# A 16-head attention over 512 keys: collection copies move from VectorE to ScalarE, their transposes stand later, and a third bank for transposed scores

## The edit

ScalarE makes both copies instead of VectorE. The copy of the sums stands behind the exponential at the step where VectorE had it (r = 2), and the copy of the features nine steps behind it. TensorE transposes the sums two steps after that copy instead of one, and the features at step r = 2 of the batch after the one where it did so before, four steps later. VectorE's reciprocals and normalise move from r = 0 and 1 to r = 2 and 3 of the same batch. Bank 7, unused in this stage until the end, becomes a third bank for transposed scores. Behind the loop the last tile is handled in the same order, with ScalarE making both copies.

```diff
@@ -179,7 +179,7 @@
 
 
 
-        S_BANK, ST_BANK, O_BANK = (0, 1, 2), (3, 4), (5, 6)
+        S_BANK, ST_BANK, O_BANK = (0, 1, 2), (3, 4, 7), (5, 6)
 
         def s1(i, n=1):
             return sm[:, i:i + n]
@@ -711,6 +711,18 @@
             for step in range(VALUES_AHEAD, len(VALUES[2])):
                 context_values(2, step)
 
+            def collect(t):
+
+                act.wait_ge(s["lo_ps"], 4 * t + 4)
+                nc.scalar.copy(osum[:, t % 2, :].rearrange("p (g b q) -> p b g q", g=4, b=4),
+                               PS[:, O_BANK[t % 2], :].rearrange("p (b g q) -> p b g q", g=4, b=4))\
+                    .then_inc(s["lo_cp"], 1)
+
+            def to_features(t):
+
+                act.wait_ge(s["lo_tp"], 2 * t + 2)
+                nc.scalar.copy(qTs[:, tile(t)], PS[:, O_BANK[t % 2], 0:128]).then_inc(s["lo_ev"], 1)
+
             for n in range(R * B + LAG_T):
                 b, r = n // R, n % R
                 i = n - LAG_T
@@ -718,8 +730,14 @@
                     act.wait_ge(s["lt_ps"], i + 1)
                     if i >= 12:
                         act.wait_ge(s["lo_ps"], i // R - 2)
-                    nc.scalar.activation(pt(i), PS[:, ST_BANK[i % 2], :], ACT.Exp, scale=s1(M_ES))\
+                    nc.scalar.activation(pt(i), PS[:, ST_BANK[i % 3], :], ACT.Exp, scale=s1(M_ES))\
                         .then_inc(s["lt_exp"], 1)
+                if i >= 22 and i % 16 == 6:
+                    collect(i // 16 - 1)
+                if i >= 22 and i % 16 == 15:
+                    to_features(i // 16 - 1)
+            collect(T - 1)
+            to_features(T - 1)
             rows_to_features(4)
             self_attention(1)
             rows_to_features(5)
@@ -1163,15 +1181,8 @@
             def clip_transposed(i):
 
                 dve.wait_ge(s["lt_raw"], i + 1)
-                sc = PS[:, ST_BANK[i % 2], :]
+                sc = PS[:, ST_BANK[i % 3], :]
                 V.tensor_scalar(sc, sc, s1(M_LO), s1(M_HI), ALU.max, ALU.min).then_inc(s["lt_clipped"], 1)
-
-            def collect(t):
-
-                dve.wait_ge(s["lo_ps"], 4 * t + 4)
-                V.tensor_copy(osum[:, t % 2, :].rearrange("p (g b q) -> p b g q", g=4, b=4),
-                              PS[:, O_BANK[t % 2], :].rearrange("p (b g q) -> p b g q", g=4, b=4))\
-                    .then_inc(s["lo_cp"], 1)
 
             def by_tokens(t):
 
@@ -1191,11 +1202,6 @@
                     V.tensor_tensor(o[:, :, h], by_tokens(t)[:, :, h, :, HD * h:HD * h + HD],
                                     rd[:, :, h].unsqueeze(3).broadcast_to([128, 2, R, HD]), ALU.mult)\
                         .then_inc(s["lo_norm"], 1)
-
-            def to_features(t):
-
-                dve.wait_ge(s["lo_tp"], 2 * t + 2)
-                V.tensor_copy(qTs[:, tile(t)], PS[:, O_BANK[t % 2], 0:128]).then_inc(s["lo_ev"], 1)
 
             def long_maxima(clipped):
 
@@ -1219,12 +1225,8 @@
                         if clipped and 0 <= R * b + r - LAG_T < R * B:
                             clip_transposed(R * b + r - LAG_T)
                         done = b - COLLECT_LAG
-                        if done >= 3 and done % 4 == 3 and r == 2:
-                            collect(done // 4)
-                        if done >= 3 and done % 4 == 0 and r in (0, 1):
-                            (reciprocals, normalise)[r](done // 4 - 1)
-                        if done >= 3 and done % 4 == 0 and r == 3:
-                            to_features(done // 4 - 1)
+                        if done >= 4 and done % 4 == 0 and r >= 2:
+                            (reciprocals, normalise)[r - 2](done // 4 - 1)
 
             n_links = links[0]
             with dve.If(in_bounds != 0):
@@ -1232,11 +1234,9 @@
             links[0] = n_links
             with dve.If(in_bounds == 0):
                 long_maxima(True)
-            collect(T - 1)
             reciprocals(T - 1)
             normalise(T - 1)
             V.tensor_tensor(diag[:, 0:64], s1(M_NAN, 64), s1(M_NAN, 64), ALU.not_equal).then_inc(s["gm_diag"], 1)
-            to_features(T - 1)
             dve.wait_ge(s["gm_ps"], n_gmax[0] + 1)
             link(V.tensor_reduce(s1(M_V + 1), PS[:, 7, 0:128], AX, ALU.max))
             link(V.tensor_scalar(flags[:, 1:2], s1(M_V + 1), 0.0, None, ALU.is_gt))
@@ -1663,13 +1663,13 @@
 
                 b, r = i // R, i % R
                 pe.wait_ge(s["ls_rows"], b + 1)
-                if i >= 2:
-                    pe.wait_ge(s["lt_exp"], i - 1)
+                if i >= 3:
+                    pe.wait_ge(s["lt_exp"], i - 2)
 
                 def products(p0, p1, start):
 
                     for k in range(4):
-                        last = mm(PS[:, ST_BANK[i % 2], tile(k)], kst[p0:p1, r, 512 * b + 128 * k:512 * b + 128 * k + 128],
+                        last = mm(PS[:, ST_BANK[i % 3], tile(k)], kst[p0:p1, r, 512 * b + 128 * k:512 * b + 128 * k + 128],
                                   qe[p0:p1, r, b, :], start=start and k == 0, skip_group_check=True)
                     return last
 
@@ -1726,9 +1726,9 @@
                         for i in (n - LAG_O, n - LAG_O + 1):
                             outputs(i // 4, i % 4)
                     done = b - COLLECT_LAG
-                    if done >= 3 and done % 4 == 3 and r == 3:
-                        sums_to_tokens(done // 4)
-                    if done >= 3 and done % 4 == 0 and r == 2:
+                    if done >= 4 and done % 4 == 0 and r == 0:
+                        sums_to_tokens(done // 4 - 1)
+                    if done >= 4 and done % 4 == 1 and r == 2:
                         heads_to_features(done // 4 - 1)
 
             with pe.If(in_bounds == 0):
```

## The computation

```python
def _L1_xattn_ref(query, key_value, Wq, bq, Wk, bk, Wv, bv, Wo, bo):
    H, D = 16, 8                      # heads, head size
    q, k, v = ...                     # (16 batches, 16 heads, 32 or 512 rows, 8)
    attn = jnp.einsum('bhqd,bhkd->bhqk', q, k) * D ** -0.5
    attn = jnp.clip(attn, -10000.0, 10000.0)
    attn = jax.nn.softmax(attn, axis=-1)
    attn = jnp.where(jnp.any(jnp.isnan(attn)), 1.0 / Nkv, attn)
    x = jnp.einsum('bhqk,bhkd->bqhd', attn, v).reshape(B, Nq, Cq)
    return x @ Wo + bo
...
x = x + _L1_xattn_ref(_layernorm(x), ctx_768, ...)
```

## Where the time went without the edit

| what | value |
|---|---|
| time, median of 3 (lowest, highest) | 304.24 us (303.93, 304.67) |
| the profiled execution: its own time, its span | 304.37 us, 302.6 us |
| TensorE matmul busy over the span | 241.1 us (80%) |
| VectorE, ScalarE, GpSimd busy | 231.2, 179.8, 75.2 us |
| long attention | from about 202 us to 269 us of the span |
| 206 to 214 us: TensorE busy, granted clock | 6.45 of 8 us, 0.50 |
| 214 to 254 us: TensorE, VectorE, ScalarE busy | 39.1, 35.3, 29.4 of 40 us; clock 0.97 to 1.00 |
| 254 to 266 us: TensorE, VectorE, ScalarE busy | 9.96, 5.01, 7.69 of 12 us; clock 1.00 |
| ScalarE copy of 128x512 float32 out of a bank (line 583) | mean 585 ns, 15 of them |

### Its profile

How to read it: one execution, slowest core, us unless ns; L and a number is a source line. 1 busy time by engine, 2 the same in 40 slices (tenths; PEclk the granted TensorE clock), 3 DMA queues, 4 the chain that set the end, 5 groups by cost and what they waited for, 6 DMA issues and landing times.

```text
span 302.6 us, 8408 instructions
## 1 busy us (share of the span) xinstructions
PE 241.1 (80%) x3397; PEld 160.2 (53%) x3398; DVE 231.2 (76%) x560; ACT 179.8 (59%) x319; POOL 75.2 (25%) x246
## 2 busy tenths in 40 slices
PE   0157878797978888977999998857999999849845
PEld 0112322453634347866787887633676767635733
DVE  4896999897897999675566866597799989176854
ACT  2863989695564675454835680593776767603710
POOL 4022415090000011004000000606565656211001
PEclk9999999799999999999999999995899999977985
DMA  6999943515660297999500000000000000000001
GB/s 164 267 359 210 176 42 1 3 24 95 99 104 4 56 216 158 200 227 394 198 12 2 2 0 4 0 4 0 4 3 4 3 5 2 6 0 0 4 2 35
DMA packets 46016, 23.39 MB, mean 77 GB/s; under 512 B 41861, under 2 KB 43405, under 8 KB 44822
## 3 DMA queue, kind: packets, MB, share of 16 engines
q1 hardware_dynamic: 45975, 22.81, 36.6%
HBM read 16.06 MB, written 4.74 MB: 69 GB/s over the span
## 4 chain that ended last, share of the span: by engine, by line
PE 43%; DVE 38%; ACT 8%; issue 4%; POOL 4%; DMA 1%; POOLq 0%; DVEq 0%; ACTq 0%
PE PS L1269 39%; ACT big L478 4%; DVE big L941 3%; DVE sm L880 3%; DVE sm L817 3%; DVE yq L950 3%; POOL rstd L373 3%; DVE w L1055 2%; DVE sm L1211 2%; DVE sm L1054 2%; PE PS L1397 1%; DVE tern L829 1%; DVE w L1059 1%; DVE bn L743 1%; DMA x<-x_in 1%
## 5 line engine op out<-in xcount | busy, mean ns | idle before, releaser
L1211 DVE TENSOR_REDUCE sm<-PS 128x1 f32<-128x512 f32 x64 | 41.8, 685 | 6.6 <-PE PS L1269 5.9
L373 POOL TENSOR_TENSOR rstd<-veps,mhalf 128x1 f32<-128x1 f32 x24 | 12.6, 552 | 118.9 <-DVE veps L752 118.9
L721 ACT ACTIVATE yq<-PS,sm 128x512 f32<-128x512 f32 x44 | 28.4, 685 | 14.5 <-PE PS L1269 14.5
L1269 PE MATMUL PS<-big,yq 96*128 96x512 f16 x64 | 26.7, 421 | 3.6 <-ACT yq L478 3.3
L478 ACT ACTIVATE big<-PS,cols,sm 128x512 f32<-128x512 f32 (+1 forms) x32 | 27.0, 892 | 2.3 <-PE PS L1269 2.0
L1269 PE MATMUL PS<-yq,big 99*128 99x128 f16 x256 | 26.0, 228 | 1.9 <-POOL yq L435 1.6
L1269 PEld LDWEIGHTS PS<-yq,big 99*128 99x128 f16 x256 | 19.5, 101 | 11.0 <-POOL yq L435 3.4
L1269 PE MATMUL PS<-yq,tern 128*128 128x512 f16 (+1 forms) x48 | 20.1, 419 | 3.2 <-ACT big L478 1.6
L880 DVE TENSOR_REDUCE sm<-big 128x1 f32<-128x512 f32 x32 | 20.2, 680 | 2.4 <-ACT big L478 1.7
L435 POOL COPY yq<-w 3x128 f16<-3x128 f16 x64 | 18.4, 287 | 10.5 <-DVE w L1217 7.4
L1269 PE MATMUL PS<-noff,tern 128*128 128x512 bf16 (+1 forms) x48 | 19.6, 408 | 0.0
(11 more groups left out here) (286 smaller groups left out, 594.1 us busy)
## 6 DMA issues: line engine op xcount, KB each, us to landing
big<-yq SPq DMA_DIRECT2D x24, 256.0 KB, 5.0
cx<-ctx_in SPq DMA_DIRECT2D x8, 384.0 KB, 9.3
yq<-w_mix SPq DMA_DIRECT2D x1, 2304.0 KB, 11.2
w_mix<-w_in SPq DMA_DIRECT2D x1, 2048.0 KB
w_mix<-w_in SPq DMA_DIRECT2D x16, 128.0 KB, 3.0
w<-w_mix SPq DMA_DIRECT2D x1, 2048.0 KB, 8.9
wa<-wa_in SPq DMA_DIRECT2D x1, 1156.0 KB, 17.2
sa<-wx_in SPq DMA_DIRECT2D x1, 768.0 KB, 12.9
```

The lines of the kernel that those rows point to most:

```text
L373: pool.tensor_tensor(rstd[:, t:t + 1], veps[:, t:t + 1], mhalf[:, t:t + 1], ALU.pow)\
L721: nc.scalar.activation(pt(i), PS[:, ST_BANK[i % 2], :], ACT.Exp, scale=s1(M_ES))\
L1211: V.tensor_reduce(s1(M_MX + i % 8), PS[:, S_BANK[i % 3], :], AX, ALU.max, negate=True)\
L1269: return nc.tensor.matmul(o, lhsT, rhs, start=start, stop=stop, **kw)
```

## Measured

Change in run time: -0.75%.

The changed kernel takes 302.51 us (median of 7, 301.62 to 303.64) beside 304.54 us before in the same runs: a ratio of 0.9925, 95% interval 0.9898 to 0.9952. Timed once more in another session it was 303.11 us beside 305.43 us, 0.9912 (0.9880 to 0.9943). By the ratio 0.9925 that is about 2.3 us of the 304.24 us of before. The ratio is drawn from all executions and not from the two medians, which alone give 2.0 us (0.9933). The profiled execution has a span of 301.9 us.

A forecast was written before the change was run, and what follows sets the result against it. TensorE was taken to set the pace, held by waits for VectorE's copy of the sums and for normalise. Gains of 1.2 + 0.6 + 0.3 = 2.1 us gave 302.1 us, range 301.2 to 303.3 us.

The forecast's parts named there:

- The two waits: TensorE's waits for the copy of the sums and for normalise should vanish: 0.6 us each for two tiles, 1.2 us.
- the strongest way to a slower kernel: Moved reciprocals and normalise delay GpSimd's parts and the rows by 0.6 us a tile; about 305.0 us, slower 0.04.
- The other half of that rival: At each tile, ScalarE's copies hold up the exponentials by as much more, 0.6 us; about 305.0 us, slower 0.04.
- The third tile: Without its copy on VectorE ahead of the last maximum, the way to the stage's end starts 0.6 us earlier.
- The end: Last tile: ScalarE's shorter copy, and the features' copy gone from VectorE's queue ahead of the NaN test: 0.3 us together.
- the queue: Last tile: the 0.29 us copy of the features leaves VectorE's queue ahead of the NaN test; put at 0.2 us.
- The third bank: Third bank for transposed scores: not what relieves TensorE, only slack for ScalarE with its extra copy; no gain counted.

## Looking back

### Why the prediction was right

The prediction gave 302.1 us, 2.1 us less than before, in a range of 301.2 to 303.3 us, and said that two waits of TensorE in the middle of the stage and a copy ahead of the last maximum make up the gain. The kernel took 302.51 us beside 304.54 us, a ratio of 0.9925 (0.9898 to 0.9952), or 2.3 us on the 304.24 us that the prediction started from. The trace shows 2.40 us less between VectorE's transpose of the maxima of batch 6 and its first copy_predicated behind the stage; every number below without another source is a part of this stretch.

**Main cause.** Two things of about equal weight. TensorE no longer stands still for the copy of the sums and for normalise, because the transposes that need them come one and four steps later: 1.18 us over the first two tiles. And VectorE's queue is free of copies where the end of the stage hangs on it, ahead of the last maximum (0.69 us, of which 0.60 us come of the engine alone) and ahead of the NaN test (0.33 us). ScalarE's shorter copy and the third bank bring 0.1 us each.

**The two waits, 0.6 us a tile: right.** Measured were 0.61 and 0.57 us. They belong to the later places, not to the engine: with the copies left on VectorE and only the places changed, the tiles gained 0.59 and 0.58 us; with the copies moved to ScalarE and the places left, they lost 0.09 and 0.07 us. In that last kernel VectorE was idle for 1.07 us at the tile, and TensorE had waited for the copy all the same: taking load from an engine gained nothing there, because TensorE's next instruction still needed the result of the short chain.

**The size came out right by luck, through two errors that cancel.** The prediction took 0.6 us a tile from the idle times in front of the two transposes and counted nothing against it. The waits that vanished had cost 0.81 us a tile, by the distances between the starts of TensorE's matmuls (0.26 us at the transposes of the sums, 0.55 us at that of the features), and about 0.2 us a tile came back: the reciprocals, now between two maxima, delay the maxima that GpSimd splits, and TensorE waits for the rows that come of them (0.44 us between scores and transposed scores instead of 0.23 us). With the reciprocals one step earlier, where VectorE has 0.2 us idle, each tile took 0.22 us less; 0.81 less 0.22 us is the 0.6 us that was measured. This is the mechanism that the prediction named as the strongest way to a slower kernel; it acts, at a third of the 0.6 us a tile given there. The other half of that rival, ScalarE's copies holding up the exponentials and TensorE behind them, costs nothing at the tiles: with two banks instead of three the tiles took the same to 0.01 us.

**The third tile, 0.6 us: right.** From the transposed maxima of batch 14 to those of batch 15 it is 3.16 instead of 3.85 us. With only the places changed it stays at 3.76 us, with ScalarE's copies and the places left it is 3.25 us; so 0.60 of the 0.69 us are the engine's, as forecast, and 0.09 us come with the places. The way also runs as forecast: in the changed kernel TensorE waits 0.37 us at this point for the rows that GpSimd writes.

**The end, 0.3 us: mis-sized.** It measured 0.53 us, from VectorE's last transpose of maxima to the first copy_predicated. From the start of the last copy to the first copy_predicated it is 3.20 us (263.03 to 266.23) instead of 3.62 us (264.81 to 268.43): 0.42 us. Some 0.1 us of this is ScalarE's copy, 0.59 us against VectorE's 0.69 us; the Trainium skill, in the specifications of "VectorE: DVE Perf Modes", places ScalarE closer to PSUM and VectorE closer to SBUF, and these two copies out of PSUM agree in direction. The rest is the queue: the test starts 0.52 us behind the matmul of the maxima's check (265.20 to 265.72) instead of 0.85 us (267.08 to 267.93), since the copy of the features is no longer ahead of it. The prediction had put the copy at 0.1 us and the queue at 0.2 us: the queue, 0.33 us, was the term taken too small. The last 0.1 us lies ahead of the copy and belongs to the third bank.

**The third bank, put at nothing: nearly right.** The changed kernel with two banks instead of three took for the whole stretch 39.16 against 39.06 us. The 0.1 us lies at the end: from the last transposed maxima to the start of the last outputs it is 4.77 us in both kernels with two banks and 4.66 or 4.67 us in three kernels with three.

**The parts don't add up, and the prediction did not say so.** With only the places changed the stretch is 0.66 us shorter, with only the engine changed 0.96 us, both with the third bank, 1.62 us together, against 2.40 us for both. The later places with VectorE's copies lengthen the end by 0.60 us: the third tile's features are then copied so late, ending at 262.2 us, that VectorE comes to the last copy 0.77 us after the last outputs are ready, at 264.24 us; that the time goes into leaving its branch is inferred, not shown. The old places with ScalarE's copies make TensorE wait about 0.1 us longer at each tile. Each half spoils what the other needs.

**Open.** With ScalarE's copies and every place as before, the kernel was timed twice, at ratios of 0.9922 and 0.9942, where its stretch, 0.96 us shorter, gives 0.9968; half an interval is 0.35 and 0.27%. Part of it may lie behind the stage. From the first copy_predicated to the end of the span, both profiles of that kernel take 34.2 us, as the single profile of before does, and the two of the change 35.7 and 35.6 us, with TensorE's clock low for longer. If the timed executions of before mostly had the longer end, that would be the missing part; no run shows it, and the cause stays open.

### What to carry to other kernels

When an in-order engine waits at a fixed place for a short chain on another engine, first move the consumer a few steps down its own program, and only then ask which engine makes the copy; the first removes the wait in the middle, the second matters where the end of the stage hangs on the copying engine's queue. Put the displaced work where the profile shows that engine idle, and check every second chain that passes through it: here 0.25 us of reciprocals in the wrong step cost 0.22 us a tile. Read what a wait costs from the distances between starts: the profile names 0.33 us idle ahead of the transpose of the features, and the distance grew by 0.55 us. Where single times scatter by a per cent, cut the stage at one instruction that all kernels share: these stretches repeated to 0.01 us.

### What the runs showed of the hardware

Part of the scatter of the times is TensorE's clock, by when it rises. The stage begins after a stretch with little for TensorE, at a granted clock of 0.50, the 1.2 GHz level. From the transposed maxima of batch 0 to those of batch 6 all kernels do the same work but for the third bank, and it took 20.65 us before, 20.81 and 20.80 us in the two profiles of the change, 20.58 us in the change with the reciprocals one step earlier, 19.59 us in the change with two banks, 19.53 us with the later places but VectorE's copies (places alone), and 19.78 and 20.14 us in two profiles of one and the same kernel, ScalarE's copies at the old places (engine alone). The granted clock orders them: it rose from 0.50 to 1.00 about 8.1 us behind the transposed maxima of batch 0 in before, 8.6 and 8.5 us in the change, 8.0 us with the reciprocals moved, 5.8 us with two banks, 5.6 us with the places alone, and 6.2 and 7.0 us with the engine alone; the later it rose, the longer the stretch, in all eight profiles. Answers by stretch (busy time of the engines, granted clock, DMA) show it: 210 to 214 us of before, and below it the same of two banks.

```profile
210.00:214.00 4.00, 4.00 (x52) 2.66 (x51) 3.08 (x6) 3.10 (x5) 2.49 (x11) 0.50 0.01 4
```

```profile
210.00:214.00 4.00, 4.00 (x89) 2.85 (x87) 3.55 (x7) 3.34 (x6) 2.74 (x12) 0.83 0.01 4
```

The Trainium skill, "TensorE: Matmul & The Clock Gate", Part 1, says that the number of matmuls at the low level varies from run to run of the same kernel; the two profiles of the engine alone, with the rise at 6.2 and at 7.0 us and 0.36 us between their stretches, agree.

The same thing stands behind the stage. The four 128x512 matmuls that open the next layer, in the timelines of before and of after:

```profile
275.56 2.12 PE L1269 MATMUL PS<-xT,wa 128*128 128x512 f32 x4 [0.25 <-ACT xT L590]
```

```profile
273.56 3.35 PE L1269 MATMUL PS<-xT,wa 128*128 128x512 f32 x4 [0.25 <-ACT xT L590]
```

In the profile of the change they come 2.0 us earlier but take 1.2 us longer, so that its span is only 0.7 us shorter. Over all profiles they took 2.12 (before), 3.35 and 3.34 (the change), 3.43 (reciprocals moved), 3.37 (places alone), 2.80 (two banks), 2.00 and 2.48 us (engine alone). The granted clock around the end of the stage falls into two groups. It was at 0.50 for about 6.8 us in before, with two banks and in both profiles of the engine alone, where it had fallen 0.5 to 1.6 us behind the first copy_predicated; and for about 10.2 us in the other four, where it had fallen within 0.2 us of it. Behind that copy_predicated the span goes on for 34.2 to 34.6 us in the first group and for 35.6 to 36.8 us in the second. Whether the shorter stage brings the slow case more often, or chance does, can't be told from one profile of before; the times, with their 2.3 us, don't show such a loss.

With the later places and the copies on VectorE, VectorE was idle for 2.80 us between its last instruction in a branch and its first behind it, 0.77 us of it after what it waited for was done.
